# A four-stage graph and mixture kernel: an output product in high and low parts, and work moved at three seams

## The edit

In the adjacency stage ScalarE takes sums and squares of the first six row tiles after the first block and normalises them after the fifth; GpSimd adds the identity to nine of the ten blocks, each as it is copied. At the mixture's head, TensorE multiplies ones by a tile without further use (`keep_clock`), nine of ten bias products go before the ordering product, and the first gathered rows are turned without ScalarE's copy. In the drain, TensorE projects values, queries and keys of the first head tile by tile as each normalised tile is transposed, and ScalarE and VectorE make that head's high and low parts there, into banks and tiles that the attention stage takes over. In the last stage the shared hidden columns and the output weights are split in high and low parts, and the output product runs in two passes of four chunks.

```diff
+                act.wait_ge(k.x_in, 16)
+                for t in range(EARLY):
+                    nc.scalar.activation(k.XN[:, t, :], k.X[:, t, :], ACT.Copy, accum_out=SUM[:, t:t + 1]).then_inc(summed, 1)
...
+                    nc.scalar.activation(k.XN[:, t, :], k.X[:, t, :], ACT.Identity, bias=SHIFT[:, t:t + 1],
+                                         scale=k.RSTD[:, t:t + 1]).then_inc(early_rows, 1)
...
+                for t in range(NT - 1):
+                    pool.wait_ge(turned_copied, 3 * t + 5)
+                    own_neighbour(nc.gpsimd, t)
...
+                for i in range(7):
+                    keep_clock(ybank[1][:, :])
                 D1.tensor(nc, pe, k, tbank[0], tbank[1])
...
-                for t in range(6):
+                for t in BIAS_ORDER[0:9]:
                     add_bias(t)
+                pe.wait_ge(hot, 1)
+                for i in range(3):
+                    keep_clock(tbank[0][:, :])
...
-                for t in range(6, NT):
-                    add_bias(t)
+                add_bias(BIAS_ORDER[9])
+                for i in range(4):
+                    keep_clock(tbank[0][:, :])
...
-                turn_slots(0)
+                pe.wait_ge(gathered, 1)
+                turn_rows(SLOTS[:, 0, :])
...
-                nextnorm.tensor(nc, k, pe)
+                def project_first(t):
+                    pe.wait_ge(nextnorm.taken, t + 1)
...
+                    i = t // 4
+                    for c in range(DC):
+                        last = nc.tensor.matmul(bank[i][0:TP, 128 * (t % 4):128 * (t % 4 + 1)], k.XT[:, c, t * TP:(t + 1) * TP], k.WV[:, c, :],
+                                                start=c == 0, stop=c == DC - 1)
...
+                    for c in range(DC):
+                        last = nc.tensor.matmul(bank[5 + i][:, TP * (t % 4):TP * (t % 4 + 1)], k.WQK[0][:, c, :], k.XT[:, c, t * TP:(t + 1) * TP],
+                                                start=c == 0, stop=c == DC - 1)
...
+                nextnorm.tensor(nc, k, pe, project_first)
...
+                def shared_out(part):
+                    pe.wait_ge(shared_low, part + 1)
+                    for t in range(NT):
...
+                        for j in range(HP):
+                            for n, (rows, weights) in enumerate(((HIDHIGH, SHAREDHIGH), (HIDHIGH, SHAREDLOW), (HIDLOW, SHAREDHIGH))):
+                                last = nc.tensor.matmul(bank[2 + t % 4][0:TP, :], rows[:, j, t * TP:(t + 1) * TP], weights[:, j, :],
+                                                        start=j == 0 and n == 0, stop=part == 1 and j == HP - 1 and n == 2)
...
-                    for j in range(HC):
-                        nc.tensor.matmul(bank[2 + t % 4][0:TP, :], HID(j, t * TP, TP), WSHARED[:, j, :], start=j == 0, stop=False)
...
+                shared_out(0)
+                for j in range(HP, HC):
+                    shared_rows(j)
+                shared_out(1)
```

More of the change, by code:

```diff
@@ L122, in adjacency_stage, with own_neighbour @@
         norm = norm_semaphores(sem, "g")
+        summed, early_rows, own_added = sem("summed"), sem("early_rows"), sem("own_added")
+        EARLY = 6
+        SUM, MINUS, SQUARE, SHIFT = (k.STATS[:, i, :] for i in range(4))
+        def own_neighbour(engine, t):
+            engine.tensor_tensor(k.AT[:, t, t * TP:(t + 1) * TP], k.AT[:, t, t * TP:(t + 1) * TP],
+                                 k.IDENT[0:TP, 0:TP], ALU.add).then_inc(own_added, 1)
         with nc.Block() as block:
@@ L222, in _, with count_block @@
                 dve.sem_inc(hot_ready, ET)
-                with dve.Fori(0, NT) as b:
+                def count_block(b):
                     lo = dve.value_load(table[0:1, bass.ds(5 * b, 1)], min_val=0, max_val=ET - 1)
@@ L233, in _ @@
                                                     src_e[:, bass.ds(t + s, 1)], None, ALU.is_equal).then_inc(hot_ready, 1)
-                dve.wait_ge(k.x_in, 16)
-                normalise_rows_vector(nc, k, dve, k.X, k.XN, norm, step)
+                with dve.Fori(0, 4) as b:
+                    count_block(b)
+                dve.wait_ge(norm.std, 1)
+                nc.vector.reciprocal(k.RSTD[:, 0:EARLY], k.STD[:, 0:EARLY]).then_inc(norm.rstd, 1)
+                dve.wait_ge(norm.rstd, 1)
+                nc.vector.tensor_tensor(SHIFT, MINUS, k.RSTD[:, 0:EARLY], ALU.mult).then_inc(norm.rstd, 1)
+                with dve.Fori(4, NT) as b:
+                    count_block(b)
+                dve.wait_ge(k.x_in, 16)
+                for t in range(EARLY, NT):
+                    nc.vector.bn_stats(k.STATS[:, t, :], k.X[:, t, :]).then_inc(norm.stats, 1)
+                for t in range(EARLY, NT):
+                    dve.wait_ge(norm.stats, t - EARLY + 1)
+                    nc.vector.bn_aggr(k.MV[:, t, :], k.STATS[:, t, :]).then_inc(norm.moments, 1)
+                dve.wait_ge(norm.std, 2)
+                nc.vector.reciprocal(k.RSTD[:, EARLY:NT], k.STD[:, EARLY:NT]).then_inc(norm.rstd, 1)
+                dve.wait_ge(norm.rstd, 3)
+                for t in range(EARLY, NT):
+                    nc.vector.tensor_scalar(k.XN[:, t, :], k.X[:, t, :], k.MV[:, t, 0:1], k.RSTD[:, t:t + 1],
+                                            ALU.subtract, ALU.mult).then_inc(step, 1)
                 dve.wait_ge(turned_copied, 3 * NT + 2)
-                for t in range(NT):
-                    nc.vector.tensor_tensor(k.AT[:, t, t * TP:(t + 1) * TP], k.AT[:, t, t * TP:(t + 1) * TP],
-                                            k.IDENT[0:TP, 0:TP], ALU.add).then_inc(step, 1)
+                own_neighbour(nc.vector, NT - 1)
             @block.tensor
@@ L333, in copy_turned, with two_blocks @@
                                              ACT.Copy).then_inc(turned_copied, 1)
-                copy_counts(0, 0)
-                with act.Fori(0, NT // 2 - 1) as u:
+                def two_blocks(u):
                     for p in range(2):
@@ L339, in _ @@
                         copy_counts(2 * u + p + 1, 1 - p)
+                copy_counts(0, 0)
+                act.wait_ge(k.x_in, 16)
+                for t in range(EARLY):
+                    nc.scalar.activation(k.XN[:, t, :], k.X[:, t, :], ACT.Copy, accum_out=SUM[:, t:t + 1]).then_inc(summed, 1)
+                act.wait_ge(summed, EARLY)
+                nc.scalar.activation(MINUS, SUM, ACT.Copy, scale=-1.0 / D).then_inc(summed, 1)
+                act.wait_ge(summed, EARLY + 1)
+                for t in range(EARLY):
+                    nc.scalar.activation(k.XN[:, t, :], k.X[:, t, :], ACT.Square, bias=MINUS[:, t:t + 1],
+                                         accum_out=SQUARE[:, t:t + 1]).then_inc(summed, 1)
+                act.wait_ge(summed, 2 * EARLY + 1)
+                act.wait_ge(ident_done, 1)
+                nc.scalar.activation(k.STD[:, 0:EARLY], SQUARE, ACT.Sqrt, bias=k.EPSC[0:TP, 0:1], scale=1.0 / D).then_inc(norm.std, 1)
+                with act.Fori(0, 2) as u:
+                    two_blocks(u)
+                act.wait_ge(norm.rstd, 2)
+                for t in range(EARLY):
+                    nc.scalar.activation(k.XN[:, t, :], k.X[:, t, :], ACT.Identity, bias=SHIFT[:, t:t + 1],
+                                         scale=k.RSTD[:, t:t + 1]).then_inc(early_rows, 1)
+                with act.Fori(2, NT // 2 - 1) as u:
+                    two_blocks(u)
                 copy_turned(NT - 2, 0)
                 copy_counts(NT - 1, 1)
+                act.wait_ge(norm.moments, NT - EARLY)
+                nc.scalar.activation(k.STD[:, EARLY:NT], k.MV[:, EARLY:NT, 1], ACT.Sqrt, bias=k.EPSC[0:TP, 0:1]).then_inc(norm.std, 1)
                 copy_turned(NT - 1, 1)
-                normalise_rows_scalar(nc, k, act, norm)
 def normalise_rows_vector(nc, k, dve, src, dst, s, done):
@@ L799, in mixture_stage @@
         D1 = Sorted(nc, k, ctx, "m_", R1, TOP1)
-        bank = [pb(f"mbank{i}", [128, 512], F32) for i in range(8)]
+        bank = [k.score[:, 512 * i:512 * (i + 1)] for i in range(3)] + [k.turn[:, 512 * i:512 * (i + 1)] for i in range(3)] + [k.message[:, :], k.ff[:, :]]
         ybank, tbank, hbank = bank[0:4], bank[4:6], bank[6:8]
-        nextnorm = NextNorm(sem, "a", bank[0:4])
+        nextnorm = NextNorm(sem, "a", bank[3:5])
         w_ready = [sem(f"w_ready{p}") for p in range(2)]
@@ L906, in _ @@
                                                 bass.IndirectOffsetOnAxis(D1.INDEX[:, r, t:t + 1], 0)).then_inc(back_in[n % BACK], 16)
+                for p in range(2):
+                    pool.wait_ge(w_ready[p], 16 * R1)
+                pool.memset(k.KLOW[DOWN, :].bitcast(F32), 0.0).then_inc(k.klow_zeroed, 1)
             @block.vector
@@ L1061, in _, with keep_clock @@
                 nextnorm.scalar(nc, k, act)
+                for p in range(2):
+                    act.wait_ge(w_ready[p], 16 * R1)
+                act.wait_ge(k.bias_in, 48)
+                act.wait_ge(k.scaled, 2)
+                for i, (c0, w) in enumerate(SPANS):
```

(70 more changed lines are left out.)

185 lines of the change are left out of this document (120 added, 65 removed).

## What the kernel has to compute

```python
x = x + gnn(layernorm(x))        # h = x + segment_sum(x[src], dst); (h @ W.T + b), normalised over the rows
x = x + moe(layernorm(x))        # 16 experts, the best 4 of each row, weighted by softmax
x = x + attention(layernorm(x))  # 8 heads over the edges, softmax per receiver, @ W_ff.T + b_ff
x = x + ffn(layernorm(x))        # below
...
h_shared = silu(a) * b           # a, b = split(flat @ shared_in_w.T)
out_shared = h_shared @ shared_out_w.T + shared_out_b
routed = cnt @ expert_out_bias   # plus comb[:, e] * (h_expert @ expert_out_weight[e].T), 2 of 8 experts per row
return out_shared + routed
```

## Where the time went without the edit

| | before |
|---|---|
| median of three runs | 1619.76 us (1614.93 to 1622.31) |
| profiled execution, its span | 1618.82 us, 1617.0 us |
| TensorE busy | 1445.3 us (89%) |
| VectorE, ScalarE, GpSimd busy | 734.7, 644.2, 352.6 us |
| 146.13 to 161.76 | last edge tile done to first product of the graph stage |
| 300 to 360 us | granted clock 0.67; TensorE busy 45.02 us |
| 580 to 620 us | granted clock 0.50; TensorE busy 14.58 us |
| 1530.86 to 1612.03 us | the output product of the last stage |

### One profiled run, no edit

One profiled execution on the slowest core, in us unless ns is written; L12 is line 12 of the kernel. 1 busy time (PEld: TensorE's weight loads), 2 busy tenths in 40 slices (PEclk: granted clock), 3 DMA queues, 4 the chain that ended last, 5 costly groups with the idle time before them and its releaser, 6 DMA issues. The chain is left out here.

```text
span 1617.0 us, 23033 instructions
## 1 busy us (share of the span) xinstructions
PE 1445.3 (89%) x7478; PEld 1086.9 (67%) x7479; DVE 734.7 (45%) x1438; ACT 644.2 (40%) x1118; POOL 352.6 (22%) x339
## 2 busy tenths in 40 slices
PE   5996999869999827999999999986999999989998
PEld 3565455637666615887887887875878788778733
DVE  6998330591000354674675674678521222123300
ACT  0134223435555423775675775763311222221100
POOL 0000000024222663011111121100031454753100
PEclk9998999959999967999999999997999999999999
DMA  3000992126666751243343343352043556653111
GB/s 95 0 1 0 392 409 108 64 97 200 213 206 208 222 156 40 26 61 62 41 62 61 50 58 46 54 135 69 11 129 99 189 176 226 197 178 103 54 32 32
DMA packets 114378, 184.44 MB, mean 114 GB/s; under 512 B 23264, under 2 KB 45792, under 8 KB 114305
## 3 DMA queue, kind: packets, MB, share of 16 engines
q0 software_dynamic: 39952, 72.72, 20.6%
q1 hardware_dynamic: 74333, 110.73, 19.8%
q10 hardware_dynamic: 20, 0.00, 0.0%
HBM read 95.01 MB, written 70.41 MB: 102 GB/s over the span
## 5 line engine op out<-in xcount | busy, mean ns | idle before, releaser
L1238 POOL DMA_DIRECT2D X<-OUTS x70 | 59.3, 848 | 364.9 <-ACT OUTS L1389 299.8
L1302 DVE TENSOR_TENSOR PTL<-turn,PTH 125x1000 fp32r<-125x1000 f32 (+1 forms) x160 | 121.9, 803 | 34.6 <-ACT PTH L1402 34.0
L1281 DVE CUSTOM_DVE_ANT_0 PROB<-score,NM 125x1250 f32<-125x1250 f32 x80 | 116.4, 1455 | 16.0 <-PE score L1484 15.9
L1402 ACT ACTIVATE PTH<-turn 125x1000 fp32r<-125x1000 f32 (+1 forms) x160 | 102.0, 691 | 52.4 <-PE turn L1519 52.1
L276 PE MATMUL pA<-hot_src,hot_dst 125*125 125x500 bf16 (+1 forms) x576 | 113.1, 351 | 10.5 <-DVE hot_src L232 10.5
L999 DVE SCALAR_TENSOR_TENSOR X<-RES,m_WEIGHT,X 125x512 f32<-125x512 f32 x40 | 29.9, 751 | 200.4 <-DMA RES<-m_rows_out,m_INDEX 200.4
L1107 PEld LDWEIGHTS mbank<-SLOTST,W 128*128 128x128 f32 x752 | 91.7, 195 | 42.5 <-issue 41.4
L1519 PE MATMUL turn<-IDENT,PROB 125*125 125x125 f32 x800 | 106.4, 282 | 9.5 <-DVE PTL L1302 8.9
L1381 ACT ACTIVATE PROB<-PROB,TOP 125x1250 f32<-125x1250 f32 x80 | 107.2, 1340 | 14.5 <-DVE TOP L1281 13.9
L1519 PEld LDWEIGHTS turn<-IDENT,PROB 125*125 125x125 f32 x800 | 98.9, 195 | 17.9 <-issue 17.4
L1484 PE MATMUL score<-KHIGH,Q 128*125 128x500 f32 (+1 forms) x240 | 89.6, 373 | 22.8 <-DVE TOP L1281 18.3
(11 more groups left out here) (377 smaller groups left out, 2880.8 us busy)
## 6 DMA issues: line engine op xcount, KB each, us to landing
X<-OUTS POOLq DMA_DIRECT2D x70, 250.0 KB, 4.0
W<-w SPq DMA_DIRECT2D x32, 512.0 KB, 4.5
WRAW<-out_w POOLq DMA_DIRECT2D x16, 1024.0 KB, 7.1
f_rows_in<-BLANK SPq DMA_DIRECT2D x2, 7424.0 KB, 51.1
m_rows_out<-BLANK SPq DMA_DIRECT2D x1, 14080.0 KB, 38.5
SLOTS<-f_rows_in SPq DMA_DIRECT2D x50, 256.0 KB, 2.7
m_rows_out<-OUT SPq DMA_DIRECT2D x47, 256.0 KB, 3.4
f_rows_out<-BLANK SPq DMA_DIRECT2D x1, 6912.0 KB, 44.4
```

Source lines behind the costliest of these rows:

```text
L1281: nc.vector.tensor_tensor_reduce(out=five(PROB[u % 3][:, :]), in0=blocks5(score[0:TP, 0:1280]), in1=five(k.NM[:, u % NT, :]), scale=1.0, s ...
L1302: nc.vector.tensor_tensor(pt_tiles(PTL, u, t0, n), turn_tiles(t0, n), pt_tiles(k.PTH, u, t0, n), ALU.subtract).then_inc(prob_low, 1)
L1402: nc.scalar.activation(pt_tiles(k.PTH, u, t0, n), turn_tiles(t0, n), ACT.Copy).then_inc(prob_high, 1)
```

## On the chip

The edit saved 1.1% of the run time.

The changed kernel takes 1600.28 us, the median of four runs (1597.24 to 1602.62), against 1618.1 us (1614.93 to 1622.31) for the kernel before, which is here the median of four runs too: ratio 0.9887, 95% interval 0.9856 to 0.9918. That is 17.8 us faster, inside the range; the point of the forecast, 1590 us, lies 10 us too low.

What follows compares the result with a forecast made beforehand. At four seams TensorE or the engine feeding it was taken to stand on the path. End -14, adjacency -6.5, mixture's head -4 and seam to attention -5.5 sum to -30 us: 1590 us, 1578 to 1604 in 8 of 10 cases.

Steps and rivals of the forecast that it cites:

- the end: Last stage: split output product takes 5.5 us a tile instead of 7.06, less waiting between two passes: -14 us.
- The adjacency stage: After the last edge tile: six row tiles move to ScalarE, nine identity additions to GpSimd: -6.5 us.
- the mixture's head: Mixture's start: products kept running hold the clock, one copy goes, bias products leave the first turning's front: -4 us.
- The copy that was to go: Mixture's head, first turning: one copy goes, a part of that term's -4 us.
- The seam to attention: Projections move by tile into the drain, ending near 628; scores start near 633 us: -5.5 us.
- The way to a slower kernel: TensorE at lower clock through drain (13 us later) and second output pass (27 us more): 1635 us; slower 0.05.

## Review

### Why the prediction was mostly right, and where its sum went wrong

The forecast was 1590 us, 30 us faster; measured were 1600.28 against 1618.1 us, 17.8 us faster (ratio 0.9887, interval 0.9856 to 0.9918). Three of its four terms came out within about 2 us of their size, one of them by luck, and the fourth had the wrong sign.

The main cause of the gain is the end. Forecast: the output product in high and low parts saves 1.55 us a tile over ten tiles, less some waiting, -14 us. Measured: 12.0 us from the start of the last six hidden chunks to the last addition (168.0 us before, 156.1 after); with the last stage alone put back, the kernel took 1615.8 us, 15.5 us more, of which 3 us arose ahead of that stage. The mechanism was right and the term 2 us too large: a tile takes 2.98 us in the first pass and 2.80 in the second, 5.78 for the old 7.06, where the forecast put 5.5.

The adjacency stage: forecast -6.5 us from moving six tiles of ten off VectorE. Measured -5.8 us at the first graph product. Statistics and scaling fell from 6.02 and 4.65 us to 2.46 and 1.92 as reckoned, and the identity additions on VectorE, to which the forecast gave no price, from 2.07 to 0.28. The stretch behind the last edge operation fell from 15.6 to 8.1 us, but that last edge operation ended 1.7 us later (1.4 to 2.5 in the six traces with this stage; why is not shown), so the term came out by two omissions that nearly cancel. No run has this stage changed alone; with it and the last stage changed, head and seam as before, the kernel took 1599.8 us, 18.9 less than the kernel before beside it (1618.69).

The step that failed is the mixture's head: forecast -4 us, "products kept running hold the clock", and bias products "leave the front of the first turning". Measured: it costs 6.5 us. With no fillers and the bias products in their old order (the copy ahead of the first turning still left out) the kernel took 1593.76 us (1588.99 to 1596.72), 6.5 less than the full change. (In the profiled one of these executions, the slowest of the four, the last stored half came 7.0 us sooner, but most of that was lost in attention behind a transfer; the 6.5 us rest on the medians.) The forecast looked at the products behind the gather and not at what the same instructions do ahead of it. The product that computes the gather's row numbers stands in TensorE's program behind nine bias products and three fillers, and it waited for them: its operands were there at 344.9 us, and it started at 350.7, as the last filler ended. From the gates' exponent to the first gather took 25.8 us with the change, 19.9 before, 22.4 without those three fillers and 20.3 with neither fillers nor moved bias products. The lead of 7.8 us that the adjacency stage had handed on was 2.0 us at the first gather. Nor was the clock held up to that product: it was at 2.4 GHz (0.93 granted) from 322 to 330 us, over the fillers themselves and small transposes, and at 1.2 GHz (0.50) from 330 to 347, when the bias products ran at 0.85 us an instruction.

What the fillers did give lay where the forecast saw it, and was lost there too. The first half's 16 products took 3.1 us in place of 3.8, and they began 6.5 us after the first gather in place of 7.5; yet the fifth half was copied for its store 33.5 us after the first gather, before 31.8. What set the pace there was not tested. The copy that was to go gave nothing at that place: with the head otherwise as before, the first half's products began 7.5 us after the first gather, with the copy and without it.

The seam to attention: forecast -5.5 us; 6.0 measured, as the difference of two kernels that have the adjacency stage and the end in common and the old order of the head (1593.76 with the new seam, 1599.8 with the old; their times overlap at 1595.57 to 1596.72, so the size is uncertain by several us). In the traces of the kernel before and the changed one it is 8.2 us up to the second mask. The size was right by luck, as a sum of two errors. The forecast had TensorE at the lower clock with 2.7 us a tile, the projections' end near 628 and scores near 633 us. The clock was at 1.00 from 600 to 616 us, a tile took VectorE's 2.2 us, the projections ended at 618.6, and the first score came at 624.45, 11.6 us gained when the lead that came along is taken off. Attention then gave part back: 1.0 us since the first scores ran at 1.2 GHz after the pause of 5.9 us ahead of them (with the old seam, after a pause of 3.1 us, they ran at 2.4 GHz in one trace and at 1.2 in another, so that part is not the seam's alone), and 2.4 us between the first mask and the second, where ScalarE's table load (1.28 us) had lain in front of the first mask and now lies behind it, and a subtraction on VectorE grew from 0.69 to 1.68 us.

The way to a slower kernel that the forecast named, TensorE at the lower clock through the drain and the second output pass, did not come about: the clock was 0.56 from 590 to 600 us and 1.00 for the rest of the drain, to 616 us, and 1.00 in both passes (1464 to 1505 and 1562 to 1590 us).

In one sum: end -12.0, adjacency -5.8, seam -6.0, head +6.5, about -17 us, for 17.8 measured. The 10.5 us by which the head missed are most of the 12 us that the forecast had too much, and the 2 us of the end nearly the rest.

### What to carry to other kernels

A product that only holds the clock has a price for whatever stands behind it on the same engine: ask of each filler, and of each piece of work moved forward to fill a pause, which later instruction the next engine waits for, and when that one's operands are ready; put fillers where the engine would wait longer than they take even at the lower clock. Hand a stage over by moving its first work into the drain before it, where another engine sets the pace, and look afterwards at what the old prologue had hidden (table loads, another engine's additions), since that turns up in the first rounds of the next stage. Undo each part of a composite change by itself: here two parts alone gave 1599.8 us, the whole 1600.28, and the whole with one part left out 1593.76.

### What the hardware showed that was not expected

The clock fell while TensorE was busy. With two more fillers in each of the pauses ahead of the bias products, TensorE had work without a gap from 323.8 us on, was at 2.4 GHz at 329 us and busy for 10.00 of 10.00 us from 330 to 340; and yet from about 334 us its bias products took 1.91 us for two instructions instead of 1.12 and the clock was 0.50 (0.91 from 330 to 334 us). The products that run there have 16 rows of contraction; whether the cause lies in them or in something ahead of 330 us, no run here separates. The Trainium skill, page "TensorE: Matmul & The Clock Gate", section "Why this matters for your kernels", asks for no long idle gaps of TensorE between bursts, so as to avoid a drop. By that the clock would have stayed up; it fell with no gap, and the measurement decides.

One subtraction of VectorE, two inputs of 128 x 512, took 0.69 us when GpSimd had finished its additions and 1.68 us when they ran beside it. All five traces of kernels with the new seam have 1.68 or 1.69 us there and 0.69 or 0.70 us for the same subtraction of the other seven heads; both traces with the old seam have 0.69 us for all eight. The Trainium skill, page "SBUF — State Buffer", section "SBUF: two separate sides", calls the port pair that VectorE and GpSimd share "an exclusive lock, not a bandwidth split", for such an operation against one of GpSimd that reads SBUF. The two durations agree with that: the extra 0.99 us is less than one of GpSimd's additions (12.78 us for ten).
